# Joining the maxima of a step with three reductions and an eleventh column per pair of tiles

## The chip, the core and the metric

The kernel runs on one core of a Trainium2 chip. Its engines are TensorE (PE, with its weight loads as PEld), VectorE (DVE), ScalarE (ACT), GpSimd (POOL) and the queue of SyncE (SP), which issues most transfers. The metric is the device time of one execution in microseconds (us), as the median of three runs. All times are us unless marked ns.

## The reference

Two layers over x of shape (2, 8192, 512), float32, each as x + layernorm(f(layernorm(x))). The first f is an attention with 16 heads of 32 columns:

```
qkv = x @ w_qkv                                   # q, k, v
logits = q . k * scale, windows of 64 queries against 3*64 keys,
         only keys with -32 <= key - query <= 31  # local
lg = q . k[:, ::64] * scale                       # global: 128 keys
out = softmax(logits) @ v + softmax(lg) @ v[:, ::64]
return out @ w_out + b_out
```

The second f is a product with a matrix given by its spectrum, y = real(ifft(fft(x) @ w)) + bias. Both softmaxes subtract, in effect, the greatest logit of their row before the exponential. The change is about these row maxima: one for the local keys and one for the 128 global keys, per query and head.

## The kernel before

A first phase (`project_phase`) makes q, k and v for all rows and stores them. The second, `attention_phase`, does everything else, and the change lies in it.

**Tiling.** The 16384 rows are 32 chunks of 512 (CHUNK), a chunk is four tiles of 128 rows, and the heads are four groups of four. A step is one group of one chunk, so there are 128 steps, four per chunk. The maxima are worked on with queries on the 128 partitions.

**The maxima of a step.** Eight units, one for each tile and pair of heads. For a unit PE adds q . k to a mask in PSUM (L1120), 320 columns for each of two heads: 192 local keys and the 128 global ones, as five blocks of 64. The order of the blocks differs: in an even tile it is local, local, global, global, local, in an odd one global, global, local, local, local. DVE takes the maximum of each block (`maxr`, L1016), ScalarE seeds the bank again with the mask (L971). After the eighth unit DVE joins the block maxima (`maxc`, L1026 to L1029) into 16 local and 16 global maxima per partition. I call these three instructions a join. Before, a pair of tiles has ten block maxima, and the local ones lie at 0, 1, 4, 7, 8 and 9, the global ones at 2, 3, 5 and 6:

```
L1026 TENSOR_REDUCE  global = max over columns 2,3 | 5,6
L1027 TENSOR_REDUCE  local  = max over columns 0,1 | 7,8    (no wait on L1026)
L1029 TENSOR_TENSOR  local  = max(local, columns 4 | 9)     (waits for L1027)
```

PE transposes the result (L1130), ScalarE negates and copies it (L961) and sends it into the query rows (L965), and the logits of the same step for the exponentials are computed with it (L1142, L1152, L1161).

**The rest of a step.** ScalarE takes exponentials (L942, L949, L955), POOL cuts them to the window (`locm`, L887 and L890; `lastm`, L893) and adds overlapping parts (`sadd`, L898 and L902); PE makes outputs and sums (L1176 to L1202), DVE turns and inverts the sums (L1033, L1035, L1042) and scales (L1048), POOL scales and adds (L906, L910) and splits into two parts (L913). Once per tile come the output product and the second layer: PE L1218 into one bank, `ps_misc`; DVE adds the bias (L1055, and L1075 for the second layer), which frees the bank, takes statistics (L998, L1000), and adds with a scale (L1062, L1081), both with two inputs in SBUF besides a column; POOL makes the inverse deviation (L879, L881, and L920 for one of three norms); ScalarE applies it (L983); PE transposes (L1227), and ScalarE and DVE split the result (L989, L1070).

**Order.** Each engine has one queue, filled in the order of one table: STEP, BY_GROUP and TILE give each item a time, the items of all steps and tiles are sorted by it, and each engine issues its own in that order (L784 to L808). So the four joins of a chunk each stand at a fixed place between the other items of DVE. Semaphores count finished items. A join waits for the eighth `maxr` of its step and for the transpose of two steps before, and what stands behind it in DVE's queue waits for it in turn.

Of the kernel before, what the change touches and what calls it, by code (L numbers as in the profile page):

```python
# [21 lines left out]
F32 = mybir.dt.float32  # L22
# [3 lines left out]
ALU = mybir.AluOpType  # L26
AX = mybir.AxisListType

P = 128
BATCH, SEQ, D = 2, 8192, 512  # L30
HEADS, WIN = 16, 64
# [8 lines left out]
TILES = CHUNK // P  # L40
# [11 lines left out]
MWG = P + WIN + NGLOB  # L52
# [600 lines left out]
def attention_phase(nc, x, v_d, b_out, b_ffn, common, stacks, out):  # L653

    with ExitStack() as ctx:
        sb = lambda n, s, d: ctx.enter_context(nc.sbuf_tensor(n, s, d))
        pb = lambda n, s: ctx.enter_context(nc.psum_tensor(n, s, F32))
        sem = lambda n: ctx.enter_context(nc.semaphore(n))
        MW = P + WIN
        HALF_Q = DH // 2  # L660
        xb, yb, p_glob, qk0 = *common.xb, common.v0, common.qk0
        m_hi, m_lo, wo_hi, wo_lo = common.ht_hi[1], common.ht_lo[1], common.ht_hi[0], common.ht_lo[0]
        stacks.rest(nc, ctx)
# [11 lines left out]
        vl = [sb(f"vl{u}", [WIN, P], F32) for u in range(V_BUFS)]  # L675
        vg = [t[:, at + u * P:at + (u + 1) * P].bitcast(F32) for t, at in ((stacks.wide_rest, D), (stacks.low_rest, D)) for u in range(2)]
        p_last = sb("p_last", [P, 4, WIN], F32)
        blocks, joined = 4 * TILES * (MWG // WIN), 8 * TILES
        small = sb("small", [P, 2 * (blocks + joined)], F32)[:]
        mb = [small[:, u * blocks:(u + 1) * blocks].rearrange("p (h t b) -> p h t b", h=4, t=TILES) for u in range(2)]  # L680
        mx = [small[:, 2 * blocks + u * joined:2 * blocks + (u + 1) * joined].rearrange("p (k n) -> p k n", k=2) for u in range(2)]
        mt = sb("mt", [8 * TILES, P], F32R)
        s_inv = sb("s_inv", [P, 2, CHUNK // DH], F32)
# [2 lines left out]
        o_loc = [sb(f"o_loc{u}", [P, CHUNK], F32) for u in range(2)]  # L686
        ot_hi = sb("ot_hi", [P, KT, CHUNK], F32R)
        ot_lo = sb("ot_lo", [P, KT, CHUNK], F32R)
        bn = [sb(f"bnb{s}", [P, TILES, 6], F32) for s in range(3)]
        mv = [sb(f"mvb{s}", [P, TILES, 2], F32) for s in range(3)]  # L690
        ln_small = sb("ln_small", [P, 7, TILES], F32)
        ve, rs, nm = [ln_small[:, s, :] for s in range(3)], [ln_small[:, 3 + s, :] for s in range(3)], ln_small[:, 6, :]
# [13 lines left out]
        glob_joined, pair_joined, loc_joined = sem("glob_joined"), sem("pair_joined"), sem("loc_joined")  # L706
# [10 lines left out]
        bn_done = [sem(f"bnb_done{s}") for s in range(3)]  # L717
        aggr_done = [sem(f"aggrb_done{s}") for s in range(3)]
# [94 lines left out]
        with nc.Block() as block:  # L813
# [181 lines left out]
            def _(dve):  # L995
                def stats(k, c, i, src):
                    n = c * TILES + i + 1
                    nc.vector.bn_stats(bn[k][:, i, :], src).then_inc(bn_done[k], 1)  # L998
                    dve.wait_ge(bn_done[k], n)
                    nc.vector.bn_aggr(mv[k][:, i, :], bn[k][:, i, :]).then_inc(aggr_done[k], 1)  # L1000

                def item(name, s, i):
                    if name == "centre":
# [7 lines left out]
                            nc.vector.tensor_scalar(b[:], b[:], b_mean[:, n:n + 1], None, ALU.subtract).then_inc(bias_centred, 1)  # L1011
                    if name == "maxr":
                        u = 8 * s + i
                        tile, heads = i // 2, slice(2 * (i % 2), 2 * (i % 2) + 2)
                        dve.wait_ge(mx_scored, u + 1)
                        nc.vector.tensor_reduce(mb[s % 2][:, heads, tile, :],  # L1016
                                                ps_mx[u % 2][:, :, 0:MWG].rearrange("p h (b n) -> p h b n", n=WIN), axis=AX.X,
                                                op=ALU.max).then_inc(mx_taken, 1)
                    if name == "maxc":
                        if s > 1:  # L1020
                            dve.wait_ge(sc_scored, unit(s - 2, "mt", 0) + 1)
                        dve.wait_ge(mx_taken, 8 * s + 8)
                        pairs = mb[s % 2].rearrange("p h (t u) b -> p (h t) (u b)", u=2)
                        dst = mx[s % 2].rearrange("p k (n u) -> p k n u", u=2)
                        two = lambda lo, step: bass.AP(tensor=pairs.tensor, offset=pairs.offset + lo, ap=[pairs.ap[0], pairs.ap[1], [step, 2], [1, 2]])
                        nc.vector.tensor_reduce(dst[:, 1, :, :], two(2, 3), axis=AX.X, op=ALU.max).then_inc(glob_joined, 1)  # L1026
                        nc.vector.tensor_reduce(dst[:, 0, :, :], two(0, 7), axis=AX.X, op=ALU.max).then_inc(pair_joined, 1)  # L1027
                        dve.wait_ge(pair_joined, s + 1)
                        nc.vector.tensor_tensor(dst[:, 0, :, :], dst[:, 0, :, :], pairs[:, :, 4::5], ALU.max).then_inc(loc_joined, 1)  # L1029
                    if name == "sums":  # L1030
                        dve.wait_ge(sg_done, s + 1)
                        at_least(dve, olm_done, s)
# [2 lines left out]
                        nc.vector.reciprocal(s_inv[:].rearrange("p k b -> p b k"),  # L1035
                                             s_t[:].rearrange("p (b r) -> p b r", r=DH)[:, :, ::HALF_Q]).then_inc(s_inverted, 1)
                    if name in ("rglob", "rloc"):
                        kind, dst, done = (1, r_glob, rglob_made) if name == "rglob" else (0, r_loc, rloc_made)
# [17 lines left out]
                    if name == "outs":  # L1056
                        dve.wait_ge(y_added, n)
                        stats(0, s, i, yb[:, i, :])
# [5 lines left out]
                    if name == "x1s":  # L1064
                        dve.wait_ge(x1_done, n)
                        stats(1, s, i, xb[:, i, :])
                    if name == "trl":
                        at = unit(s, "tr", i)
# [7 lines left out]
                    if name == "ffns":  # L1076
                        dve.wait_ge(z_added, n)
                        stats(2, s, i, yb[:, i, :])
# [5 lines left out]
                for it in ORDER:  # L1084
                    item(*it)
# [148 lines left out]
def build(nc, x, w_qkv, w_out, b_out, w_real, w_imag, b_ffn, dft_d, mask_d, ident_d, out):  # L1234
    dram = lambda n, shape: nc.dram_tensor(n, shape, F32, kind="Internal").ap()
    q_hi_d, q_lo_d = dram("q_hi_d", (D, TOK)), dram("q_lo_d", (D, TOK))
    k_hi_d, k_lo_d = dram("k_hi_d", (D, BATCH * PSEQ)), dram("k_lo_d", (D, BATCH * PSEQ))
    v_d = dram("v_d", (BATCH * PSEQ, D))
    kg_hi_d, kg_lo_d = dram("kg_hi_d", (D, BATCH * NGLOB)), dram("kg_lo_d", (D, BATCH * NGLOB))
    bias_d = dram("bias_d", (1, BATCH * PSEQ))  # L1240
    with ExitStack() as ctx:
        common = Common(nc, ctx)
        stacks = Stacks(nc, ctx, common, (q_hi_d, q_lo_d, k_hi_d, k_lo_d, kg_hi_d, kg_lo_d, bias_d))
        project_phase(nc, x, w_qkv, q_hi_d, q_lo_d, k_hi_d, k_lo_d, v_d, kg_hi_d, kg_lo_d, bias_d, ident_d, mask_d,
                      w_real, w_imag, dft_d, w_out, common, stacks)
        attention_phase(nc, x, v_d, b_out, b_ffn, common, stacks, out)
# [20 lines left out]
```

## Time and profile before

| what | value |
|---|---|
| median of 3 runs | 3366.96 us (3363.97 to 3368.71) |
| profiled execution | 3365.11 us, span 3363.3 us |
| PE busy | 3259.7 us, 97% |
| DVE busy | 2504.9 us, 74% |
| POOL busy | 2019.3 us, 60% |
| ACT busy | 1991.2 us, 59% |

The attention phase takes about the last two thirds of the span. There DVE and POOL are each busy for nine tenths of most slices of the profile, while before it POOL does nearly nothing, so the averages over the span say little. In a row of the time line the first number is the start in us from the span's start, the second how long the instruction took; consecutive instructions of an engine may overlap by a little. A bracket at the end names idle time in front of the row and what ended it.

### The profile page before, as it was taken

Reading aid. Unit: us, or ns where it says so; the run is one execution under the profiler, and the core shown is the slowest. Engines: PE = TensorE matmul, PEld = TensorE weight load, DVE = VectorE, ACT = ScalarE, POOL = GpSimd, SP = SyncE. Lnnn points to the kernel's source line nnn. Section 1 sums busy time; section 2 is a strip of 40 time slices with the busy share of each in tenths; the row PEclk is TensorE's granted clock in tenths of the full one; section 3 lists DMA queues with packets and bytes.
Section 4 is the critical chain, followed back from the end, with each engine's and each line's share of the span. In section 5 each row is a group of like instructions: output and inputs, shape, how many; then the busy total and the mean of one; then the engine's idle time right before and its main releaser. Section 6 shows DMA issues by size and latency. Waiting matters only on the chain.

```text
span 3363.3 us, 68869 instructions
## 1 busy us (share of the span) xinstructions
PE 3259.7 (97%) x22868; PEld 2473.6 (74%) x22868; DVE 2504.9 (74%) x4425; ACT 1991.2 (59%) x3876; POOL 2019.3 (60%) x3090
## 2 busy tenths in 40 slices
PE   7999999999999699999999999999999999999997
PEld 6888888888888557777777777777777777777775
DVE  4544444454443569999999999999999999999996
ACT  2222222222222467777777777777777777777773
POOL 0000000000000279898989888988898889888896
PEclk9999999999999789999999999999999999999999
DMA  7778787877878756676667766686667666766651
GB/s 188 226 211 240 205 244 212 234 223 213 238 205 271 153 108 144 145 163 150 144 144 157 157 144 144 149 187 144 142 149 164 143 142 149 165 142 142 149 136 39
DMA packets 538311, 572.53 MB, mean 170 GB/s; under 512 B 55752, under 2 KB 354344, under 8 KB 538024
## 3 DMA queue, kind: packets, MB, share of 16 engines
q1 hardware_dynamic: 457992, 533.97, 63.7%
q10 hardware_dynamic: 79744, 34.70, 5.8%
q8 instruction: 160, 2.62, 0.3%
q14 instruction: 127, 1.04, 0.1%
q0 software_dynamic: 288, 0.20, 0.0%
HBM read 330.98 MB, written 203.23 MB: 159 GB/s over the span
## 4 chain that ended last, share of the span: by engine, by line
PE 30%; POOL 29%; DVE 3%; issue 2%; ACT 1%; ACTq 0%; POOLq 0%; DVEq 0%
PE ps_misc L1218 9%; POOL qk L887 5%; POOL qk L890 5%; POOL qk L898 5%; PE ps_mx L1120 4%; PE ps_sc L1142 4%; POOL ot_lo L913 3%; PE ps_os L1189 3%; POOL o_loc L906 3%; PE ps_os L1195 3%; POOL o_loc L910 2%; POOL ln_small L881 2%; PE ps_os L1176 2%; PE ps_os L1202 2%; PE ps_sc L1161 1%
## 5 line engine op out<-in xcount | busy, mean ns | idle before, releaser
L1016 DVE TENSOR_REDUCE small<-ps_mx 128x10 f32<-128x640 f32 x1024 | 803.4, 803 | 141.2 <-PE ps_mx L1120 137.3
L971 ACT ACTIVATE ps_mx<-mask 128x640 f32<-128x640 bf16 x1022 | 717.7, 711 | 121.6 <-DVE small L1016 112.3
L520 PE MATMUL po<-ht_hi,w_both 128*128 128x512 f32 x2048 | 639.5, 391 | 1.5 <-ACT ht_hi L302 1.5
L942 ACT ACTIVATE qk<-ps_sc 128x384 f32<-128x384 f32 (+1 forms) x1024 | 442.0, 460 | 331.7 <-PE ps_sc L1142 315.9
L520 PEld LDWEIGHTS po<-ht_hi,w_both 128*128 128x128 f32 x2048 | 385.7, 188 | 86.2 <-issue 4.2
L887 POOL TENSOR_SCALAR_AFFINE_SELECT qk<-qk 128x512 f32<-128x512 f32 (+1 forms) x512 | 325.0, 635 | 135.5 <-ACT qk L942 133.8
L520 PE MATMUL po<-ht_lo,w_both 128*128 128x512 f32 x1024 | 399.8, 390 | 0.0
L890 POOL TENSOR_SCALAR_AFFINE_SELECT qk<-qk 128x512 f32<-128x512 f32 x512 | 325.2, 635 | 35.0
L898 POOL TENSOR_TENSOR qk<-qk 128x256 f32<-128x256 f32 x384 | 323.4, 842 | 8.2
L524 PE MATMUL po<-w_both,ht_hi 128*128 128x512 f32 x1024 | 320.8, 390 | 0.8 <-DVE w_both L371 0.8
L955 ACT ACTIVATE v<-ps_sc 128x512 f32<-128x512 f32 x512 | 289.4, 592 | 7.3 <-PE ps_sc L1161 7.3
L333 ACT ACTIVATE qk<-po 128x512 fp32r<-128x512 f32 x128 | 71.2, 599 | 350.6 <-PE po L524 189.9
L333 ACT ACTIVATE o_hi<-po 128x512 fp32r<-128x512 f32 x128 | 71.4, 599 | 350.3 <-PE po L524 158.8
L273 POOL CAST kg_hi<-o_hi 128x32 f32 (+1 forms) x16 | 8.2, 510 | 428.1 <-DVE o_lo L439 428.1
L998 DVE BATCH_NORM_STATS2 bnb<-xb 128x6 f32<-128x512 f32 x384 | 261.9, 682 | 3.5
L439 DVE TENSOR_TENSOR o_lo<-po,o_hi 128x512 fp32r<-128x512 f32 x128 | 81.0, 679 | 242.6 <-ACT o_hi L333 242.6
L273 POOL CAST kg_hi<-qk 128x32 f32 (+1 forms) x16 | 8.5, 532 | 415.2 <-DVE o_lo L439 394.3
L439 DVE TENSOR_TENSOR o_lo<-po,qk 128x512 fp32r<-128x512 f32 x128 | 80.5, 678 | 222.0 <-ACT qk L333 222.0
L881 POOL TENSOR_TENSOR ln_small<-ln_small,mhalf_b 128x1 f32<-128x1 f32 x384 | 220.2, 573 | 32.0
L1120 PE MATMUL ps_mx<-ks,w_both 97*128 97x320 f32 x1024 | 220.9, 328 | 2.7 <-ACT ps_mx L971 2.7
L524 PEld LDWEIGHTS po<-w_both,ht_hi 128*128 128x128 f32 x1024 | 192.3, 188 | 41.1 <-DVE w_both L371 1.3
L520 PEld LDWEIGHTS po<-ht_lo,w_both 128*128 128x128 f32 x1024 | 192.9, 188 | 39.3
(159 smaller groups left out, 7819.6 us busy)
## 6 DMA issues: line engine op xcount, KB each, us to landing
xb<-in_L_attn_x SPq DMA_DIRECT2D x256, 256.0 KB, 6.4
w_both<-q_hi_d SPq DMA_DIRECT2D x256, 256.0 KB
q_lo_d<-o_lo SPq DMA_DIRECT2D x32, 1024.0 KB, 8.6
k_lo_d<-o_lo SPq DMA_DIRECT2D x32, 1024.0 KB, 10.1
w_both<-q_lo_d SPq DMA_DIRECT2D x128, 256.0 KB
vw<-v_d SPq DMA_DIRECT2D x128, 256.0 KB, 5.0
out<-xb SPq DMA_DIRECT2D x128, 256.0 KB, 3.0
bt<-at ACTq DMA_DIRECT2D x496, 64.0 KB, 6.0
```

Of the source, the lines that this page charges most:

```text
L520: last = nc.tensor.matmul(po[bank(o, u)][:], wa[:, k, o * P:(o + 1) * P], ha[u][:, k, :], start=start, stop=stop)
L524: last = nc.tensor.matmul(po[bank(o, u)][:], ha[u][:, k, t * P:(t + 1) * P], wa[:, k, 2 * D:3 * D], start=start, stop=stop)
L881: pool.tensor_tensor(rs[k][:, i:i + 1], ve[k][:, i:i + 1], mhalf[:], ALU.pow).then_inc(rs_done[k], 1)
L887: pool.affine_select(early, early, [[0, 4], [1, WIN if i == 0 else P]], ALU.is_ge, 0.0, base=WIN - 1 if i == 0 else -1, channel_multiplier ...
L890: pool.affine_select(late, late, [[0, 4], [-1, P]], ALU.is_ge, 0.0, base=0, channel_multiplier=1).then_inc(loc_masked, 1)
L898: pool.tensor_tensor(p_sum[:, i, :, :], p_loc[:, i, :, P:MW], p_loc[:, i + 1, :, 0:WIN], ALU.add).then_inc(s_added, 1)
L942: nc.scalar.activation(p_loc[:, tile, 2 * hp:2 * hp + 2, lo:MW], ps_sc[n % 2][:, 0:2 * MW].rearrange("p (h n) -> p h n", h=2)[:, :, lo:MW] ...
L955: nc.scalar.activation(p_glob[:, i, :], ps_sc[n % 2][:], ACT.Exp, scale=SCALE).then_inc(sc_exped, 1)
L971: nc.scalar.activation(ps_mx[u % 2][:, :, 0:MWG], mask[:, turn:turn + 1, :].to_broadcast([P, 2, MWG]), ACT.Copy).then_inc(seeded, 1)
L1016: nc.vector.tensor_reduce(mb[s % 2][:, heads, tile, :], ps_mx[u % 2][:, :, 0:MWG].rearrange("p h (b n) -> p h b n", n=WIN), axis=AX.X, op= ...
L1120: last = nc.tensor.matmul(ps_mx[u % 2][:, n, 0:MWG], qs[g][0:ROWS_MAX, 2 * pair + n, tile * P:(tile + 1) * P], ks[g][0:ROWS_MAX, 2 * pair ...
L1218: last = nc.tensor.matmul(ps_misc[:], pick(a), w[:, k, :], start=k == 0 and n == 0, stop=k == KT - 1 and n == 2)
```

## The change

The maximum of two local blocks per tile no longer goes to the result, but back into the table of block maxima. A pair of tiles now has eleven columns (PAIR) instead of ten. The second instruction writes max(0, 1) to column 5 and max(7, 8) to the new column 10; the third is a reduction over columns 4, 5 and 9, 10 in place of the TENSOR_TENSOR. Since column 5 holds a global maximum that the first instruction reads, the second now waits for the first (`glob_joined`). The table is indexed by pair of tiles, so `maxr` writes to other columns, as many as before. The tile for the statistics has two slots instead of four. The time table is the same.

```diff
--- before.py
+++ after.py
@@ -658,6 +658,7 @@
         sem = lambda n: ctx.enter_context(nc.semaphore(n))
         MW = P + WIN
         HALF_Q = DH // 2
+        BLOCKS, PAIR = MWG // WIN, 2 * (MWG // WIN) + 1
         xb, yb, p_glob, qk0 = *common.xb, common.v0, common.qk0
         m_hi, m_lo, wo_hi, wo_lo = common.ht_hi[1], common.ht_lo[1], common.ht_hi[0], common.ht_lo[0]
         stacks.rest(nc, ctx)
@@ -675,9 +676,9 @@
         vl = [sb(f"vl{u}", [WIN, P], F32) for u in range(V_BUFS)]
         vg = [t[:, at + u * P:at + (u + 1) * P].bitcast(F32) for t, at in ((stacks.wide_rest, D), (stacks.low_rest, D)) for u in range(2)]
         p_last = sb("p_last", [P, 4, WIN], F32)
-        blocks, joined = 4 * TILES * (MWG // WIN), 8 * TILES
+        blocks, joined = 2 * TILES * PAIR, 8 * TILES
         small = sb("small", [P, 2 * (blocks + joined)], F32)[:]
-        mb = [small[:, u * blocks:(u + 1) * blocks].rearrange("p (h t b) -> p h t b", h=4, t=TILES) for u in range(2)]
+        mb = [small[:, u * blocks:(u + 1) * blocks].rearrange("p (k b) -> p k b", b=PAIR) for u in range(2)]
         mx = [small[:, 2 * blocks + u * joined:2 * blocks + (u + 1) * joined].rearrange("p (k n) -> p k n", k=2) for u in range(2)]
         mt = sb("mt", [8 * TILES, P], F32R)
         s_inv = sb("s_inv", [P, 2, CHUNK // DH], F32)
@@ -686,7 +687,7 @@
         o_loc = [sb(f"o_loc{u}", [P, CHUNK], F32) for u in range(2)]
         ot_hi = sb("ot_hi", [P, KT, CHUNK], F32R)
         ot_lo = sb("ot_lo", [P, KT, CHUNK], F32R)
-        bn = [sb(f"bnb{s}", [P, TILES, 6], F32) for s in range(3)]
+        bn = [sb(f"bnb{s}", [P, 2, 6], F32) for s in range(3)]
         mv = [sb(f"mvb{s}", [P, TILES, 2], F32) for s in range(3)]
         ln_small = sb("ln_small", [P, 7, TILES], F32)
         ve, rs, nm = [ln_small[:, s, :] for s in range(3)], [ln_small[:, 3 + s, :] for s in range(3)], ln_small[:, 6, :]
@@ -995,9 +996,9 @@
             def _(dve):
                 def stats(k, c, i, src):
                     n = c * TILES + i + 1
-                    nc.vector.bn_stats(bn[k][:, i, :], src).then_inc(bn_done[k], 1)
+                    nc.vector.bn_stats(bn[k][:, i % 2, :], src).then_inc(bn_done[k], 1)
                     dve.wait_ge(bn_done[k], n)
-                    nc.vector.bn_aggr(mv[k][:, i, :], bn[k][:, i, :]).then_inc(aggr_done[k], 1)
+                    nc.vector.bn_aggr(mv[k][:, i, :], bn[k][:, i % 2, :]).then_inc(aggr_done[k], 1)
 
                 def item(name, s, i):
                     if name == "centre":
@@ -1011,22 +1012,23 @@
                             nc.vector.tensor_scalar(b[:], b[:], b_mean[:, n:n + 1], None, ALU.subtract).then_inc(bias_centred, 1)
                     if name == "maxr":
                         u = 8 * s + i
-                        tile, heads = i // 2, slice(2 * (i % 2), 2 * (i % 2) + 2)
+                        pair, at = 4 * (i % 2) + i // 4, BLOCKS * (i // 2 % 2)
                         dve.wait_ge(mx_scored, u + 1)
-                        nc.vector.tensor_reduce(mb[s % 2][:, heads, tile, :],
+                        nc.vector.tensor_reduce(mb[s % 2][:, pair:pair + 3:2, at:at + BLOCKS],
                                                 ps_mx[u % 2][:, :, 0:MWG].rearrange("p h (b n) -> p h b n", n=WIN), axis=AX.X,
                                                 op=ALU.max).then_inc(mx_taken, 1)
                     if name == "maxc":
                         if s > 1:
                             dve.wait_ge(sc_scored, unit(s - 2, "mt", 0) + 1)
                         dve.wait_ge(mx_taken, 8 * s + 8)
-                        pairs = mb[s % 2].rearrange("p h (t u) b -> p (h t) (u b)", u=2)
+                        pairs = mb[s % 2]
                         dst = mx[s % 2].rearrange("p k (n u) -> p k n u", u=2)
                         two = lambda lo, step: bass.AP(tensor=pairs.tensor, offset=pairs.offset + lo, ap=[pairs.ap[0], pairs.ap[1], [step, 2], [1, 2]])
                         nc.vector.tensor_reduce(dst[:, 1, :, :], two(2, 3), axis=AX.X, op=ALU.max).then_inc(glob_joined, 1)
-                        nc.vector.tensor_reduce(dst[:, 0, :, :], two(0, 7), axis=AX.X, op=ALU.max).then_inc(pair_joined, 1)
+                        dve.wait_ge(glob_joined, s + 1)
+                        nc.vector.tensor_reduce(pairs[:, :, BLOCKS:PAIR:BLOCKS], two(0, 7), axis=AX.X, op=ALU.max).then_inc(pair_joined, 1)
                         dve.wait_ge(pair_joined, s + 1)
-                        nc.vector.tensor_tensor(dst[:, 0, :, :], dst[:, 0, :, :], pairs[:, :, 4::5], ALU.max).then_inc(loc_joined, 1)
+                        nc.vector.tensor_reduce(dst[:, 0, :, :], two(BLOCKS - 1, BLOCKS), axis=AX.X, op=ALU.max).then_inc(loc_joined, 1)
                     if name == "sums":
                         dve.wait_ge(sg_done, s + 1)
                         at_least(dve, olm_done, s)
```

## Rows read from the trace of the kernel before

**Rows 1.** Part 4 of the page: the chain that ended last, by engine.

```profile
PE 30%; POOL 29%; DVE 3%; issue 2%; ACT 1%; ACTq 0%; POOLq 0%; DVEq 0%
```

**Rows 2.** One chunk: busy PE, PEld, DVE, ACT, POOL; then clock, DMA share, GB/s.

```profile
2132.10:2199.70 67.60, 66.49 (x567) 48.53 (x565) 61.96 (x109) 52.75 (x105) 60.43 (x93) 1.00 0.69 152
```

**Rows 3.** The chain in order of time: start, us, what.

```profile
2068.01 0.18 DVE small L1026
...
2070.22 1.67 PE ps_misc L1218 x6
...
2097.65 0.42 POOL qk L887
```

**Rows 4.** Time line of DVE, join A and what follows it.

```profile
2068.01 0.19 DVE L1026 TENSOR_REDUCE small<-small 128x16 f32<-128x32 f32 x1
2068.11 0.18 DVE L1027 TENSOR_REDUCE small<-small 128x16 f32<-128x32 f32 x1
2068.32 0.44 DVE L1029 TENSOR_TENSOR small<-small 128x16 f32<-128x16 f32 x1
2068.68 0.68 DVE L998 BATCH_NORM_STATS2 bnb<-xb 128x6 f32<-128x512 f32 x1
2069.40 0.18 DVE L1000 BATCH_NORM_AGGREGATE mvb<-bnb 128x2 f32<-128x6 f32 x1
2069.50 0.67 DVE L1055 TENSOR_TENSOR xb<-ps_misc,bo 128x512 f32<-128x512 f32 x1
```

**Rows 5.** The same engine: L1081, and around joins B, C and D.

```profile
2055.10 0.74 DVE L1081 SCALAR_TENSOR_TENSOR xb<-xb,ln_small 128x512 f32<-128x512 f32 x1
...
2085.57 0.19 DVE L1026 TENSOR_REDUCE small<-small 128x16 f32<-128x32 f32 x1
...
2086.36 0.68 DVE L1048 TENSOR_TENSOR r_glob<-ps_os,r_glob 128x512 f32<-128x512 f32 x1
...
2094.06 1.56 DVE L1016 TENSOR_REDUCE small<-ps_mx 128x10 f32<-128x640 f32 x2 [1.24 <-PE ps_mx L1120]
...
2102.18 0.18 DVE L1026 TENSOR_REDUCE small<-small 128x16 f32<-128x32 f32 x1
...
2102.60 0.69 DVE L1048 TENSOR_TENSOR r_glob<-ps_os,r_glob 128x512 f32<-128x512 f32 x1
2103.69 0.69 DVE L1075 TENSOR_TENSOR xb<-ps_misc,bf 128x512 f32<-128x512 f32 x1 [0.40 <-PE ps_misc L1218]
...
2118.48 0.19 DVE L1026 TENSOR_REDUCE small<-small 128x16 f32<-128x32 f32 x1
...
2119.17 0.68 DVE L1048 TENSOR_TENSOR r_glob<-ps_os,r_glob 128x512 f32<-128x512 f32 x1
```

**Rows 6.** L1029: its group (busy, mean ns, idle), durations, who waited for it.

```profile
L1029 DVE TENSOR_TENSOR small<-small 128x16 f32<-128x16 f32 x128 | 52.3, 409 | 4.6
...
L1029 DVE TENSOR_TENSOR small<-small x128: 186/439/889, 1138.1 to 3286.2; 128x16 f32<-128x16 f32 x128
...
  PE ps_sc L1130: 3.8, 5
```

**Rows 7.** Time line of POOL.

```profile
2054.74 0.57 POOL L881 TENSOR_TENSOR ln_small<-ln_small,mhalf_b 128x1 f32<-128x1 f32 x1
2055.27 1.17 POOL L898 TENSOR_TENSOR qk<-qk 128x256 f32<-128x256 f32 x1
...
2058.27 0.73 POOL L898 TENSOR_TENSOR qk<-qk 128x256 f32<-128x256 f32 x1
...
2068.09 0.63 POOL L887 TENSOR_SCALAR_AFFINE_SELECT qk<-qk 128x512 f32<-128x512 f32 x1
...
2069.67 0.23 POOL L879 TENSOR_SCALAR ln_small<-mvb 128x1 f32<-128x1 f32 x1 [0.24 <-DVE mvb L1000]
...
2073.07 0.64 POOL L887 TENSOR_SCALAR_AFFINE_SELECT qk<-qk 128x512 f32<-128x512 f32 x1 [0.21 <-ACT qk L942]
```

**Rows 8.** Time line of PE's weight loads, behind L1055 of join A.

```profile
2070.22 0.19 PEld L1218 LDWEIGHTS ps_misc<-ht_hi,ot_hi 128*128 128x128 f32 x1 [0.34 <-DVE xb L1055]
```

## Prediction

> **What bounds the kernel now.** I read the chain that ended last first: its engines are PE and POOL, and DVE has 3% of it [rows 1]. Then the busy time of one chunk of the attention phase: 67.60 us, PE busy in nearly all of it, DVE 62 us, POOL 60 us [rows 2]. The pattern of a chunk comes back after 67.6 us, so one chunk can be read for all; the attention phase has 32. Last the chain in order of time: in each chunk it runs once through PE alone, once through POOL alone (from 2097.65 on), and once, at 2068.01, through the DVE instructions of a join, behind which PE starts the next output tile at 2070.22 [rows 3]. The reader is to see there that of the four joins of a chunk the chain holds one. I name them by their first instruction: A at 2068.01, B at 2085.57, C at 2102.18, D at 2118.48 [rows 4, 5].
>
> **The change part by part.**
>
> *The third instruction of a join.* The TENSOR_TENSOR of L1029 works on 16 elements per partition and takes 409 ns on average, 186 at least, 439 in the middle [rows 6]. It takes 0.44 in A [rows 4], where POOL's L887 runs from 2068.09 to 2068.72, and L1029 ends 0.04 behind it, at 2068.76 [rows 4, 7]. In C little is lost: the next instruction starts 0.42 after the first of the join, in A 0.67, in D 0.69, in B 0.79 [rows 4, 5]. So L1029 waits for POOL's running instruction, whatever its own work. The two TENSOR_REDUCE beside it, with one input, take 0.19 and 0.18 at the very times when POOL is busy [rows 4]. I take 0.18 for the new TENSOR_REDUCE: 32 elements in and 16 out, as L1027.
>
> *The added wait.* Today the second instruction starts 0.10 after the first (2068.01, 2068.11), without a wait between them, and the third 0.21 after the second (2068.32), behind a wait on its result [rows 4]. With the new wait on glob_joined the second starts 0.21 behind the first too. This costs 0.11 of DVE's queue. Queued behind it on DVE are the other two reduces, then L998 or L1048; PE's transpose L1130 waits for the join, but waited for it only 5 times, 3.8 us in all [rows 6]. The Trainium skill, page "VectorE: DVE Perf Modes", section "The DRAIN you can't avoid", says that a semaphore between Vector operations costs nothing extra. By it the added wait would be free, which is a rival below. The trace does not agree: 0.21 with a wait, 0.10 without one [rows 4].
>
> *A join afterwards*: 0.21 + 0.21, and 0.11 to the instruction behind it, which an unheld third instruction leaves (C: 0.42 less the 0.31 in front of it) [rows 4, 5]. That is 0.53 from its first instruction to the next one's. Saved: A 0.14, B 0.26, D 0.16; C loses 0.11. The mean of the four is 0.11, times 128 some 14.4 us of DVE time.
>
> *What of it lies on the path.* A: behind it L998, L1000 and L1055 follow one another without a gap [rows 4], PE's weight load then shows 0.34 idle until L1055 [rows 8], and POOL's L879 0.24 until L1000 [rows 7]. Both ways on, PE's and POOL's, have DVE as what ends last, by more than 0.14. Later in the same turn, at 2073.07, POOL shows 0.21 of idle until ScalarE [rows 7], again more than 0.14. So A is worth its whole 0.14 per chunk. B: the next idle time of DVE is 1.24, at 2094.06 [rows 5], and PE is the chain in that stretch; worth nothing, and if PE were faster there, at most 0.26. C: its loss of 0.11 ends in the 0.40 that DVE waits for PE at 2103.69 [rows 5]; if this idle time were gone, it would cost 0.11 per chunk, 3.4 us. D: the chain is POOL's there, so DVE's earliness helps only where it frees POOL. One place can do so: DVE's L1081 at 2055.10 (one chunk before: the join D of the chunk before it lies 67.6 earlier than 2118.48), two inputs from SBUF, 0.74 long, ends at 2055.84, and POOL's L898 at 2055.27 takes 1.17 instead of 0.73 (at 2058.27) because of it [rows 5, 7]. An L1081 that is 0.16 earlier starts at 2054.94, inside POOL's L881 (2054.74 to 2055.31) [rows 7]. If L881 holds DVE as L887 holds L1029, most of its work is done behind 2055.31, as now, and nothing is won; if this 1-column operation doesn't hold it, POOL wins up to 0.16. The hold of L1029 by L887, to the end of that instruction, is the nearest row and speaks for the first [rows 4, 7]; I take nothing, and keep 0.16 for the range. The Trainium skill, page "SBUF — State Buffer", section "Who interferes with whom", says that whoever issues first keeps the port pair of Vector and GpSimd for the whole instruction. By that L881 holds L1081 to its end and D is worth nothing; no row here shows it for an operation of one column.
>
> *The maxima.* L1016 writes as many columns as before, with 11 instead of 10 per pair of tiles, and the second reduce writes two columns five apart; no row shows what a step of the target costs. Nearest are L1026 and L1027, whose inputs have steps of 3 and 7 columns: 0.19 and 0.18 [rows 4]. I take nothing; the bounds are the 0.01 between these two, less or more for each join, 0.3 us over A's 31. *The smaller statistics tile* has the same instructions, L998 and L1000, and reuses a slot two tiles later on the same engine: nothing, no wait is added. No DMA, no instruction of another engine and no order changes.
>
> *The sum.* 0.14 by the 31 chunks behind the first, in which the pattern has set in: 4.3 us. The profiled execution took 3365.11 (span 3363.3), so 3360.8; the median of the runs is 1.85 above it, 3362.7. That is 0.13%, and less than the 0.2% (6.7 us) that a measurement of this kernel can tell from no change.
>
> **The rivals.**
>
> *D counts too.* If L881 doesn't hold L1081, A and D give 0.14 and up to 0.16: 0.30 by 31, 9.3 us, 3357.7. L1055 of that stretch waits for PE's output, which may take a few hundredths off: 3359 is as likely. Against it: L887 held L1029 to its end [rows 4, 7]. For it: L881 works on one column of its tile, and may be done with reading long before its 0.57 are over [rows 7].
>
> *DVE matters everywhere.* All four joins on the path: 14.4 us, 3352.6. For it: DVE is 62 of 67.6 us busy [rows 2]. Against it: the idle times of 1.24 and 0.40 behind B and C [rows 5].
>
> *The waits eat the gain.* If the new dependence costs more than I read, as 0.25 instead of the added 0.11, then A saves nothing: 3367.0.
>
> *The added wait is free.* If the 0.21 between L1027 and L1029 comes from what L1029 is and not from its wait, the second instruction of the new join starts 0.10 behind the first, A saves 0.25 and the kernel 7.8 us: 3359.2. For it: rows 4 show one pair with a wait and one without, and the two differ in the operation as well. Against it: L1029 starts 0.03 behind the end of L1027, as one that waited for its result would. The Trainium skill's sentence on semaphores, in "VectorE: DVE Perf Modes", stands for this case.
>
> *Slower: the order at the shared port turns.* DVE and POOL hold each other off, and who comes first is set by tenths. L1081 reaches its place 0.36 behind the start of L881 (2055.10 against 2054.74). Had DVE gained more than 0.36 there, it would come before L881 and hold that, and L898 would then start late; one more hold like L898's costs 0.44 (1.17 against 0.73) [rows 7], on POOL's part of the chain, 31 times: 13.6, less the 4.3 of A, so 9.3 slower, 3376.3. It decides from 0.36 on; D gives 0.16, and savings don't add up from one join to the next, since an idle time of DVE lies between. Unlikely at this place, but the program has eight such two-input instructions in a chunk (L1062 and L1081, one of each per tile), and I have followed only the first behind D.
>
> *No effect at all*: if the chain as inferred is wrong at A, the change stays within the idle times: 3367.0.
>
> **How the numbers follow.** Forecast (A alone) 0.40. D counts too 0.20, of which three quarters beyond 0.2%. All joins, or a turned order that helps, 0.12. The added wait is free 0.04, of which three quarters beyond 0.2%. The waits eat it, or no effect, 0.12. A turned order that costs 0.12. Faster by over 0.2%: 0.15 + 0.03 + 0.12, so 0.30. Slower: 0.12. Within: 0.58, the rest. The range goes from 3356 (D with a little more) to 3369 (no effect, and the spread of the runs, 4.7 us); it leaves out the slower case and half of "all joins", 0.18. The forecast's own range is 3360 to 3366.
>
> **What would show it.** Right: the third instruction of the join is a TENSOR_REDUCE of 0.17 to 0.19 in all 128 cases; the second starts 0.21 behind the first; 0.53 from the first to the next instruction in every join; PE's idle time behind L1055 is 0.20 instead of 0.34, POOL's at L879 0.10 instead of 0.24; a chunk takes 67.46 instead of 67.60. Wrong: a chunk of 67.60, with the idle time in front of L1055 grown elsewhere; a chunk of 67.3, with L898 behind L1081 at about 1.0 instead of 1.17 (D counted); or other durations of POOL's L898, L906 and L887 than now, in which case the order at the port has turned and the sum above doesn't hold.

## Result: 12 us faster, nearly three times the forecast

The changed kernel takes 3354.7 us in the median (3351.74 to 3360.91, 8 runs), the kernel before 3366.74 beside it; the ratio is 0.9967 with a 95% interval of 0.9955 to 0.9978. So it is faster by 0.33%, clear of the 0.2% that tell a change from none. The forecast was 3362.7 with a range from 3356.0 to 3369.0: the sign was right, the size was not, and the time lies below the range. (One run of the kernel before took 14283 us and is left out of the ratio.) Run again later on another chip, the changed kernel took 3354.09, ratio 0.9964 (0.9951 to 0.9978).

The profiled execution has a span of 3355.4, 7.9 less than that of before. First the chain that ended last, by engine; DVE has 6% of it instead of 3% [rows 1]:

```profile
POOL 29%; PE 26%; DVE 6%; issue 3%; ACT 2%; ACTq 0%; POOLq 0%; DVEq 0%
```

Then the time line of DVE in the changed kernel: L1083 (L1081 before) behind join D of one chunk, and joins A and B of the next [rows 4, 5].

```profile
2046.15 0.19 DVE L1027 TENSOR_REDUCE small<-small 128x16 f32<-128x32 f32 x1
2046.37 0.19 DVE L1029 TENSOR_REDUCE small<-small 128x16 f32<-128x32 f32 x1
2046.59 0.19 DVE L1031 TENSOR_REDUCE small<-small 128x16 f32<-128x32 f32 x1
2046.70 0.68 DVE L1050 TENSOR_TENSOR r_glob<-ps_os,r_glob 128x512 f32<-128x512 f32 x1
...
2050.30 0.74 DVE L1083 SCALAR_TENSOR_TENSOR xb<-xb,ln_small 128x512 f32<-128x512 f32 x1
...
2063.20 0.19 DVE L1027 TENSOR_REDUCE small<-small 128x16 f32<-128x32 f32 x1
...
2063.76 0.68 DVE L999 BATCH_NORM_STATS2 bnb<-xb 128x6 f32<-128x512 f32 x1
...
2080.65 0.19 DVE L1027 TENSOR_REDUCE small<-small 128x16 f32<-128x32 f32 x1
...
2081.21 0.68 DVE L1050 TENSOR_TENSOR r_glob<-ps_os,r_glob 128x512 f32<-128x512 f32 x1
```

Each join takes 0.55 or 0.56 to the next instruction: 0.22, 0.22, and 0.11 behind the third. Before it was 0.67 in A, 0.79 in B, 0.42 in C, 0.69 in D. The third instruction now has nearly one duration in all 128 joins, where before it went from 186 to 889 ns [rows 6]; and PE waited for the join 5 times, as before:

```profile
L1031 DVE TENSOR_REDUCE small<-small x128: 189/191/195, 1137.3 to 3276.9; 128x16 f32<-128x32 f32 x128
...
  PE ps_sc L1132: 2.5, 5
```

POOL, in the same stretch [rows 7]; L882, L899 and L880 are L881, L898 and L879 of before:

```profile
2050.06 0.57 POOL L882 TENSOR_TENSOR ln_small<-ln_small,mhalf_b 128x1 f32<-128x1 f32 x1
2050.59 1.04 POOL L899 TENSOR_TENSOR qk<-qk 128x256 f32<-128x256 f32 x1
2051.60 1.08 POOL L888 TENSOR_SCALAR_AFFINE_SELECT qk<-qk 128x512 f32<-128x512 f32 x1
...
2060.52 1.29 POOL L907 TENSOR_TENSOR o_loc<-o_loc,r_loc 128x512 f32<-128x512 f32 x1
...
2064.74 0.23 POOL L880 TENSOR_SCALAR ln_small<-mvb 128x1 f32<-128x1 f32 x1
```

Two things are to be seen. L899 behind L1083 takes 1.04 where it took 1.17, so POOL wins 0.13 in the stretch where POOL is the chain. And L880 behind join A no longer shows idle time over 0.2. PE's weight load behind the join waits 0.23 instead of 0.34 [rows 8], the 0.11 by which join A is shorter:

```profile
2065.30 0.19 PEld L1220 LDWEIGHTS ps_misc<-ht_hi,ot_hi 128*128 128x128 f32 x1 [0.23 <-DVE xb L1057]
```

To see where a chunk wins its time I set each instruction's start beside its start before, from join D on, with D itself as zero. Worked out from both time lines; a negative number is earlier:

```
time before  instruction (lines of before)              shift
2050.83      DVE L1026, join D                            0
2051.52      DVE L1048, behind join D                    -0.14
2056.39      POOL L887, behind the L898 after L1081      -0.12
2058.24      PE L1176                                    -0.12
2068.68      DVE L998, behind join A                     -0.24
2070.22      PE L1218, behind L1055                      -0.24
2086.36      DVE L1048, behind join B                    -0.48
2088.03      PE L1218, one of those behind L1075         -0.35
2092.94      PE L1176                                    -0.30
2097.65      POOL L887                                   -0.29
2118.48      (join D of the next chunk, first: -0.29)
```

So D gives 0.12, A 0.12, B 0.11 of which half is lost again within 5 us, C nothing. A chunk is measured below as the distance from one join A to the next, as the median of the 30 such distances behind the first: 67.64 before, 67.36 after, 0.28 less. Times 31 that is 8.6 us of the 12. Measured directly, from join A of the second chunk to that of the last, the 30 chunks take 2029.6 us before and 2021.9 after, 7.7 less.

### The profile page after: what moved, and what is told of

The parts are those of the page before. It is cut to its first block, busy times and chain, and to the rows that moved or that the text cites. A ratio compares the mean times of both kernels' runs of the same rounds, so it can differ in the third digit from the quotient of the medians.

```text
span 3355.4 us, 68869 instructions
## 1 busy us (share of the span) xinstructions
PE 3258.9 (97%) x22868; PEld 2474.6 (74%) x22868; DVE 2490.2 (74%) x4425; ACT 1988.2 (59%) x3876; POOL 2017.1 (60%) x3090
## 3 DMA queue, kind: packets, MB, share of 16 engines
q14 instruction: 128, 1.04, 0.1%
## 4 chain that ended last, share of the span: by engine, by line
POOL 29%; PE 26%; DVE 6%; issue 3%; ACT 2%; ACTq 0%; POOLq 0%; DVEq 0%
PE ps_misc L1220 7%; POOL qk L888 5%; POOL qk L891 5%; POOL qk L899 4%; PE ps_mx L1122 4%; POOL ot_lo L914 3%; PE ps_os L1191 3%; PE ps_sc L1144 3%; POOL o_loc L907 3%; PE ps_os L1197 3%; POOL o_loc L911 2%; POOL ln_small L882 2%; PE ps_os L1178 2%; DVE small L1017 2%; POOL ln_small L880 1%
## 5 line engine op out<-in xcount | busy, mean ns | idle before, releaser
L891 POOL TENSOR_SCALAR_AFFINE_SELECT qk<-qk 128x512 f32<-128x512 f32 x512 | 324.8, 634 | 35.0
L899 POOL TENSOR_TENSOR qk<-qk 128x256 f32<-128x256 f32 x384 | 320.3, 834 | 8.2
L882 POOL TENSOR_TENSOR ln_small<-ln_small,mhalf_b 128x1 f32<-128x1 f32 x384 | 219.7, 572 | 32.0
```

The lines of the kernel that those rows point to most:

```text
L882: pool.tensor_tensor(rs[k][:, i:i + 1], ve[k][:, i:i + 1], mhalf[:], ALU.pow).then_inc(rs_done[k], 1)
L891: pool.affine_select(late, late, [[0, 4], [-1, P]], ALU.is_ge, 0.0, base=0, channel_multiplier=1).then_inc(loc_masked, 1)
L899: pool.tensor_tensor(p_sum[:, i, :, :], p_loc[:, i, :, P:MW], p_loc[:, i + 1, :, 0:WIN], ALU.add).then_inc(s_added, 1)
```

## Experiments

### One join at a time

These kernels have the new table and the smaller statistics tile, and choose the join by the step (steps 0, 1, 2 and 3 of a chunk are B, C, D and A); the else branch is the join of before on the new table. layout_only takes it in every step; a_d has the new join in steps 2 and 3, a_bc in all but 2, d_bc in all but 3. Lines left out are marked `...`.

```diff
                         nc.vector.tensor_reduce(dst[:, 1, :, :], two(2, 3), ...).then_inc(glob_joined, 1)
-                        dve.wait_ge(glob_joined, s + 1)
+                        if s % GROUPS == 3:      # a_only; == 2: d_only; < 2: bc_only
+                            dve.wait_ge(glob_joined, s + 1)
...
+                        else:
+                            nc.vector.tensor_reduce(dst[:, 0, :, :], two(0, 7), ...).then_inc(pair_joined, 1)
+                            dve.wait_ge(pair_joined, s + 1)
+                            nc.vector.tensor_tensor(dst[:, 0, :, :], dst[:, 0, :, :], pairs[:, :, 4:10:5], ALU.max).then_inc(loc_joined, 1)
```

> The new join in step 3 of each chunk only (join A); the other three steps keep the old join, on the table with eleven columns. Both theories agree here, so this run sizes the term: A is worth 0.13 us per chunk by the shift of the two profiles, 31 chunks, 4.0 us: about 3362.7 beside 3366.7. If instead something other than the joins moved the time (the new table, the smaller statistics tile), this run lies at the changed kernel's 3355.

> The new join in step 2 of each chunk only (join D). Theory 1 (POOL's one-column L881 does not hold the Vector engine's L1081 to its end, so an earlier L1081 frees POOL's L898 earlier): 0.12 us per chunk, 3.7 us, 3363.0, with L898 behind L1081 at 1.05 instead of 1.17. Theory 2 (my prediction: L881 holds, D is worth nothing): 3366.7 and L898 at 1.17 as before.

> The new join in steps 0 and 1 only (B and C). Prediction: both lie in front of idle time of the Vector engine, 0 us, 3366.7. Theory 1 with what the two profiles show: the output product behind B starts 0.10 earlier and half of that remains, 0.05 us per chunk, 1.5 us, 3365.2. A rival that the joins all matter by what they save: 0.25 less 0.11 per chunk, 4.3 us, 3362.4.

> The table with eleven columns and the smaller statistics tile, but the old join in all four steps. If the joins carry the whole gain: a chunk of 67.63 us as before, ratio 1.000. If the layout has a part in it: a chunk below 67.6.

> The new join in steps 3 and 2 (A and D), B and C old. The single runs shortened a chunk by 0.06 (A), 0.05 (D) and 0.05 (B with C), the whole change by 0.27. If the gains of A and D add up but are partly lost at the old B, which POOL still holds: 0.11, a chunk of 67.52. If A and D together are what the first profile showed as steps (0.13 and 0.12) and only B's 0.05 is missing: 0.22, a chunk of 67.41.

> The new join everywhere but in D. By the single runs added: 0.11, a chunk of 67.52; by the steps of the whole change (A 0.13, B 0.05): 0.18, 67.45. The second would say that a join POOL still holds takes back what the others won.

> The new join everywhere but in A. By the single runs added: 0.10, a chunk of 67.53; by the steps of the whole change (D 0.12, B 0.05): 0.17, 67.46.

Measured, with the duration of POOL's cut of 512 columns (L890, later L891), which will be needed, as its median over the execution:

```
new join in            time     ratio (95%)               chunk    cut, ns
none (before)                                             67.64    634
none (layout_only)     3368.38  1.0003 (0.9994 to 1.0012) 67.72    637
A (a_only)             3362.87  0.9993 (0.9984 to 1.0002) 67.58    637
D (d_only)             3362.84  0.9989 (0.9980 to 0.9998) 67.58    637
B, C (bc_only)         3365.24  0.9999 (0.9990 to 1.0008) 67.59    634
A, D (a_d)             3357.13  0.9972 (0.9962 to 0.9982) 67.45    634
A, B, C (a_bc)         3361.71  0.9985 (0.9976 to 0.9994) 67.48    634
B, C, D (d_bc)         3360.48  0.9983 (0.9974 to 0.9992) 67.52    637
all (changed kernel)   3354.7   0.9967 (0.9955 to 0.9978) 67.36    634
```

The table and the statistics tile alone make nothing faster. D matters: without it the change is 0.9985, with it 0.9967, and the intervals share no more than 0.9976 to 0.9978; D alone is faster than before, if barely. In its profile POOL's L899 behind L1083's counterpart takes 1.04, while with the old joins it takes 1.15 (the time line of POOL in d_only, then in layout_only):

```profile
2056.22 0.57 POOL L882 TENSOR_TENSOR ln_small<-ln_small,mhalf_b 128x1 f32<-128x1 f32 x1
2056.76 1.04 POOL L899 TENSOR_TENSOR qk<-qk 128x256 f32<-128x256 f32 x1
```

```profile
2055.49 0.57 POOL L882 TENSOR_TENSOR ln_small<-ln_small,mhalf_b 128x1 f32<-128x1 f32 x1
2056.03 1.15 POOL L899 TENSOR_TENSOR qk<-qk 128x256 f32<-128x256 f32 x1
```

The chunks of the single runs first looked too long, 0.06 less than before where A's and D's steps are 0.12. The last column may be a part of it: each execution has one duration for the cut, 634 or 637 ns, all through. Compared with layout_only, which has 637 too, A alone saves 0.14 and D alone 0.14; compared with before (634), B and C save 0.05, A and D together 0.19, A with B and C 0.16. That the 3 ns lengthen the chunk is not shown: old_wait below has 637 as well and a chunk of 67.65. And 0.14 is more than join A can give by itself, since in a_only it is 0.12 shorter than in layout_only (0.56 for 0.68 to the next instruction).

The steps themselves don't hang on this. Measured from the first instruction of join D, as medians over 28 chunks worked out from the time lines, the instruction behind join A starts at 17.73 in a_only, 17.84 in before and 17.86 in layout_only; and L1083, or L1081 before, starts at 4.15 in d_only, 4.27 in before and 4.28 in layout_only. So each of the two gives 0.11 to 0.13 by itself. Of the rivals written for the last three runs, the sums come out between the two; why the combined chunks are not what the steps add up to was not found.

### Is it the table or the execution?

> The kernel before once more, for its profile alone. In the profiles so far POOL's cut of 512 columns (L890) takes either 634 or 637 ns all through an execution, and the run with the old joins on the new table had 637 and a chunk of 67.72 us. If that is the execution and not the table, a chunk here is 67.64 where the cut takes 634 and 67.72 where it takes 637. If the table costs 0.08, the chunk is 67.64 whatever the cut takes.

One execution: 3365.47 us, a cut of 634 ns and a chunk of 67.65. Here is how the two durations show, in before_again and in layout_only (least, median and greatest duration):

```profile
L890 POOL TENSOR_SCALAR_AFFINE_SELECT qk<-qk x512: 634/634/971, 1146.2 to 3308.8; 128x512 f32<-128x512 f32 x171
```

```profile
L891 POOL TENSOR_SCALAR_AFFINE_SELECT qk<-qk x512: 637/637/972, 1148.1 to 3312.6; 128x512 f32<-128x512 f32 x171
```

This does not decide. That the duration doesn't belong to the new table is seen from the others: the old table had 637 in old_wait below, the new one 634 in four of the runs above. But no execution with the old joins had the new table and 634, so whether the 0.08 between before and layout_only is the cut or the table stays open. The chunk of 67.65 in old_wait, with 637, speaks against the cut alone, but its joins differ too. The times, 1.0003, put no more than 0.12% on both.

### What a wait costs

```diff
                         nc.vector.tensor_reduce(dst[:, 1, :, :], two(2, 3), ...).then_inc(glob_joined, 1)
+                        dve.wait_ge(glob_joined, s + 1)
                         nc.vector.tensor_reduce(dst[:, 0, :, :], two(0, 7), ...).then_inc(pair_joined, 1)
```

This is the kernel before with that one line.

> The kernel before, with the wait on the first instruction of the join added in front of the second, nothing else. Theory 1 (the old third instruction is held by POOL and ends when POOL's instruction ends): its start moves by 0.12 but its end does not in A, B and D, so the wait costs nothing there; in C it now starts behind the start of POOL's L898 and is held to its end, about 0.7 instead of 0.19, of which the idle 0.40 hides most: 0 to 4.3 us slower, 3366.7 to 3371. Rival (the wait adds to the path wherever the join is on it): 0.12 in A and in D, 7.4 us slower, 3374.1.

3366.62 us, ratio 1.0001 (0.9992 to 1.0010), a chunk of 67.65: over a whole chunk the wait costs nothing in the old join. The time line of DVE, around its A, B, C and D (the third instruction is L1030 there):

```profile
2068.56 0.18 DVE L1026 TENSOR_REDUCE small<-small 128x16 f32<-128x32 f32 x1
2068.78 0.19 DVE L1028 TENSOR_REDUCE small<-small 128x16 f32<-128x32 f32 x1
2069.00 0.31 DVE L1030 TENSOR_TENSOR small<-small 128x16 f32<-128x16 f32 x1
...
2086.57 0.44 DVE L1030 TENSOR_TENSOR small<-small 128x16 f32<-128x16 f32 x1
...
2102.75 0.19 DVE L1026 TENSOR_REDUCE small<-small 128x16 f32<-128x32 f32 x1
...
2103.20 0.70 DVE L1030 TENSOR_TENSOR small<-small 128x16 f32<-128x16 f32 x1
...
2104.41 0.68 DVE L1076 TENSOR_TENSOR xb<-ps_misc,bf 128x512 f32<-128x512 f32 x1
...
2107.39 1.20 DVE L1082 SCALAR_TENSOR_TENSOR xb<-xb,ln_small 128x512 f32<-128x512 f32 x1
...
2119.11 0.19 DVE L1026 TENSOR_REDUCE small<-small 128x16 f32<-128x32 f32 x1
...
2119.56 0.19 DVE L1030 TENSOR_TENSOR small<-small 128x16 f32<-128x16 f32 x1
2119.66 0.68 DVE L1049 TENSOR_TENSOR r_glob<-ps_os,r_glob 128x512 f32<-128x512 f32 x1
```

The second instruction starts 0.22 behind the first, as forecast. In A the third starts 0.12 later and is 0.12 shorter, 0.31 for 0.44; in B 0.44 for 0.55. In both it ends when POOL lets it, wait or no wait. In C it now comes behind the start of POOL's L898 (2103.11) and is held to its end, 0.70 for 0.19, as written beforehand. Further on the order at the port turns: L1082 takes 1.20 where it took 0.78 in the same place, and POOL's L887 of that place is not held any more, 0.64 for 1.09, but L890 behind it is, 0.97 for 0.64:

```profile
2106.72 0.74 POOL L898 TENSOR_TENSOR qk<-qk 128x256 f32<-128x256 f32 x1
2107.41 0.64 POOL L887 TENSOR_SCALAR_AFFINE_SELECT qk<-qk 128x512 f32<-128x512 f32 x1
2108.12 0.97 POOL L890 TENSOR_SCALAR_AFFINE_SELECT qk<-qk 128x512 f32<-128x512 f32 x1
```

In D the third instruction is not held at all, because POOL's L898 starts 0.20 in front of the join there (2118.91), where before it started 0.01 in front (2118.47).

So the wait is free at A and B, where a hold swallows it, but not at every join. From the first instruction of C to L1075 (L1076 here) it was 1.51 before (2102.18 to 2103.69 [rows 5]) and is 1.66 now: C costs 0.15, and L1076 no longer has idle time in front. D, from its first instruction to the next, takes 0.55 instead of 0.69, and this gives the 0.14 back. The rival of 7.4 us slower is out.

### Without the wait, and in another order

Twelve columns per pair of tiles give each tile's joined pair a column of its own, so that nothing is overwritten and the wait can go (twelve). twelve_swap has the pairs first and the global maxima between them and the third instruction. The three statistics tiles share one allocation, to make room. The diff is that of twelve_swap, with that part left out; twelve keeps the order of the changed kernel.

```diff
-        BLOCKS, PAIR = MWG // WIN, 2 * (MWG // WIN) + 1
+        BLOCKS, PAIR = MWG // WIN, 2 * (MWG // WIN) + 2
...
-                        pair, at = 4 * (i % 2) + i // 4, BLOCKS * (i // 2 % 2)
+                        pair, at = 4 * (i % 2) + i // 4, (BLOCKS + 1) * (i // 2 % 2)
...
-                        nc.vector.tensor_reduce(dst[:, 1, :, :], two(2, 3), axis=AX.X, op=ALU.max).then_inc(glob_joined, 1)
-                        dve.wait_ge(glob_joined, s + 1)
-                        nc.vector.tensor_reduce(pairs[:, :, BLOCKS:PAIR:BLOCKS], two(0, 7), axis=AX.X, op=ALU.max).then_inc(pair_joined, 1)
+                        nc.vector.tensor_reduce(pairs[:, :, BLOCKS:PAIR:BLOCKS + 1], two(0, 8), axis=AX.X, op=ALU.max).then_inc(pair_joined, 1)
+                        nc.vector.tensor_reduce(dst[:, 1, :, :], two(2, 4), axis=AX.X, op=ALU.max).then_inc(glob_joined, 1)
                         dve.wait_ge(pair_joined, s + 1)
-                        nc.vector.tensor_reduce(dst[:, 0, :, :], two(BLOCKS - 1, BLOCKS), axis=AX.X, op=ALU.max).then_inc(loc_joined, 1)
+                        nc.vector.tensor_reduce(dst[:, 0, :, :], two(BLOCKS - 1, BLOCKS + 1), axis=AX.X, op=ALU.max).then_inc(loc_joined, 1)
```

> A column of its own for each tile's joined pair (twelve columns per pair of tiles instead of eleven), so that the second reduction overwrites nothing that the first reads, and the added wait goes. A join is 0.12 shorter than in the changed kernel: if the wait is what the second instruction's later start comes from, A gains 0.12 more per chunk and D up to 0.12 more: 3.7 to 7.4 us beyond the changed kernel, 3347.5 to 3351. If L1081 of join D is now held (it starts 0.12 behind the start of L881), D gives nothing more: 3351. If the wait costs nothing, as at 3354.8.

> Twelve columns, and the reduction of the pairs goes first, the one of the global maxima second: the wait of the third on the first is then mostly over. A join is 0.22 shorter than in the changed kernel (0.36 instead of 0.58 to the next instruction). By the sum over the path A gives 0.22 more, D up to 0.22 more, 6.8 to 13.6 us beyond it: 3341 to 3348. My prediction's slower rival says that from 0.36 of gain behind D on L1081 comes before POOL's L881 and turns the order at the port: the gain here is 0.34, at its edge; if it turns, one more hold of 0.44 per chunk, 13.6 us, eats all of it: 3355 to 3361.

> The changed kernel itself on the same chip, so that the two with twelve columns are compared with it: 3354.8, ratio 0.9967 to before.

```
kernel        time     ratio (95%)                first to next   chunk
after_again   3354.09  0.9964 (0.9951 to 0.9978)  0.55            67.36
twelve        3354.3   0.9964 (0.9952 to 0.9976)  0.42            67.23
twelve_swap   3350.4   0.9950 (0.9936 to 0.9963)  0.33            67.11
```

Join A of twelve_swap and what follows, on DVE:

```profile
2058.58 0.19 DVE L1028 TENSOR_REDUCE small<-small 128x16 f32<-128x32 f32 x1
2058.69 0.18 DVE L1029 TENSOR_REDUCE small<-small 128x16 f32<-128x32 f32 x1
2058.80 0.18 DVE L1031 TENSOR_REDUCE small<-small 128x16 f32<-128x32 f32 x1
```

The chunk goes down by 0.13 and by 0.12, for 0.13 and 0.09 or 0.10 less in each join. That is about one join's gain and not two. Behind D, the first instruction that reads PE's output (L1055 before, L1057 here) waits for PE: it starts 1.16 behind the join's first instruction in the changed kernel and in twelve and 1.14 in twelve_swap (medians over 28 chunks), with 0.06 and 0.14 of idle time in front in the last two. The instruction of POOL behind it, L898 before, takes 1.05, 1.06 and 1.03 in the median. The order at the port did not turn: L1083 still starts 0.21 or more behind the start of POOL's one-column pow. (The expectation's 0.36 instead of 0.58 to the next instruction was 0.33 instead of 0.55.) In the times only twelve_swap stands out, 3350.4 beside 3365.13 for the kernel before, 14.7 us less, and the best of all kernels here; against the changed kernel the intervals overlap. twelve has no better time than the changed kernel, although its chunk is shorter. In its profile join A of the second chunk starts at 1257.4, and at 1252.5 in after_again (before 1256.2, before_again 1254.9, after 1254.6): the start of the phase, before the pattern has set in, differs by up to 5 us between executions, and by 1.4 and 2.1 between two of one kernel. 31 times 0.13 would give 4.0.

## Why the prediction was wrong in size

- **The bound and the chain**: right. One join per chunk, A, lies on DVE's part of the chain; it gives 0.12 by the shifts and 0.11 to 0.13 in the run of A alone, against a forecast of 0.14. This term held, a little too large: the join is 0.11 shorter to its next instruction (0.67, now 0.56), not 0.14.
- **What the third instruction waits for**: right, POOL's running instruction; old_wait shows it as an end that doesn't move when the start does.
- **The length of the new join**: forecast 0.53, measured 0.55 to 0.56. The third instruction takes 0.19, not 0.18, and the spacings are 0.22, not 0.21. The added wait costs 0.12, against 0.11 read off the old join. The same two reduces start 0.10 apart without a wait (before) and 0.22 apart with one (old_wait). The Trainium skill, "VectorE: DVE Perf Modes", "The DRAIN you can't avoid", says of a chain of eight copies that the semaphore between them costs nothing extra; for these two small reduces the traces do not agree.
- **D**: the step that failed. I wrote that if L881 holds DVE nothing is won, took L887's hold of L1029 as the nearest row, and took nothing for D. In the changed kernel L1083 starts at 2050.30 and ends at 2051.04, 0.41 behind the end of L882 (2050.63). It still takes 0.74, as it did when it started 0.11 later in L881, so L882 does not set its end. Where POOL does hold such an instruction, it takes longer and ends 0.54 or 0.55 behind the holder (123 of 124 in before): L1062 of before, 2065.55 and 1.62 long, behind L906, which ends at 2066.62. So D wins nearly what it saves: 0.12 in the shifts, 0.12 to 0.13 in the run of D alone, and 0.9985 without it against 0.9967 with it. Rows 5 and 7 could not decide it: L1081 ended 0.53 behind L881, which looks like a hold's 0.55, though its 0.74 was the shortest usual duration. The trace of before decides it elsewhere. An L1062 started 0.10 behind the start of an L881 and ended 0.27 behind its end, still 0.74 long (DVE, then POOL, in before):

```profile
3343.65 0.74 DVE L1062 SCALAR_TENSOR_TENSOR xb<-xb,ln_small 128x512 f32<-128x512 f32 x1
```

```profile
3343.55 0.57 POOL L881 TENSOR_TENSOR ln_small<-ln_small,mhalf_b 128x1 f32<-128x1 f32 x1
```

  In that trace 61 of the instructions L1062 and L1081 start 0.10 to 0.45 behind the start of an L881, and all 61 take 0.74 or 0.75. How early the column's operation lets go was not measured. The Trainium skill, "SBUF — State Buffer", "Who interferes with whom", has whoever issues first keep the pair of ports for the whole instruction; in this case that fits POOL's operations of 256 and 512 columns and not this one.
- **B**: I gave it nothing, and at most 0.26 if PE were faster. It gives 0.05 by the shifts and by the chunk of bc_only; that run's time, ratio 0.9999 (0.9990 to 1.0008), cannot tell 0.05 per chunk from nothing. L1075 behind it frees the output bank, and PE's next products start 0.11 earlier, half of which stays. PE there showed no idle time over 0.2, and that is no proof that it never waits.
- **C**: right, its longer join ends in the idle time at L1077, 0.26 instead of 0.40.
- **The slower rival**: the order did not turn in the changed kernel, where L1083 comes 0.12 earlier, less than 0.36. It did turn in old_wait, at another place (behind C), and cost nothing measurable there.
- **The sum**: A 0.12, D 0.12 and B 0.05 make 0.29, and the chunk shortened by 0.28: 8.6 us, near the 9.3 of the rival "D counts too". The time shortened by 12. The 30 chunks behind the second join A took 7.7 us less in the first pair of profiles and 8.2 less in the second (2029.9 in before_again, 2021.7 in after_again), so 4 us are not of the chunks. In the two profiles of the changed kernel the second chunk's join A comes 1.7 and 3.8 earlier than in that of before, but only 0.3 and 2.4 earlier than in before_again; with a start that differs from one execution to the next this shows no gain there. The first two profiled executions also lie apart from their medians, before's 1.6 below and the changed kernel's 2.5 above. Where the rest of the 12 comes from stays open.

## What to carry to other kernels

In this kernel a small instruction on VectorE with two SBUF inputs beside a busy GpSimd cost what was left of GpSimd's instruction, so look at its least and its greatest duration: 186 and 889 ns here for 16 elements. Replacing it by one-input operations paid although it needed one more wait. When a saving seems to be absorbed by a hold, check whether the held instruction takes longer than its least duration (0.74 here was no hold, 0.92 to 1.62 was), and look through the whole trace for a row in which it starts earlier in the holder; and set every instruction's start beside its start before, which shows each place where a periodic kernel wins or loses.

## What the runs showed of the hardware

- The old join's third instruction absorbs a wait of 0.12 put in front of it where POOL holds it: 0.31 for 0.44 in A.
- POOL's pow of one column (0.57) doesn't hold a two-input VectorE instruction to its end: 61 of them in before take 0.74 or 0.75, whether they start 0.10 or 0.45 behind its start. Behind POOL's operations of 256 and 512 columns the held ones take up to 1.62 and end 0.54 or 0.55 behind (123 of 124 in before).
- Two reductions of 32 to 16 columns on VectorE start 0.10 apart without a wait (before, twelve) and 0.22 apart with one (old_wait, the changed kernel).
- POOL's cut of 512 columns takes 634 ns in some executions and 637 in others, all through one execution and on the same chip (bc_only 634, a_only 637). What sets it was not found.
